# Overlapped stage borders, spare products and reordered outputs in a six-stage transformer kernel

### What is the reference?

```python
x = x + _L0_attn_ref(_layernorm(x), ...)              # one head of 64, causal
x = x + _L0_xattn_ref(_layernorm(x), ctx_1024, ...)   # 16 heads: self and context attention, gated
x = x + _L0_ffn_ref(_layernorm(x), ...)               # 256 -> 1024, butterfly, gelu, butterfly -> 256
x = x + _L1_attn_ref(_layernorm(x), ...)              # 16 heads of 16, rotary, causal at 112 tokens
x = x + _L1_xattn_ref(_layernorm(x), ctx_1024, ...)   # 16 heads over the context, q and k RMS-normed
x = x + _L1_ffn_ref(_layernorm(x), ...)               # fp4-rounded gated ffn, width 704
```

### What was edited?

At the end of stage one TensorE gets nine products with no reader (`spare`). The last group's four contractions of stage three are put one by one into rounds -2, -1 and 0 of stage four, each into a PSUM bank of its own, their norm behind round 0. In stage four the transposes of an element's output and its output product move ahead of the maxima's transposes and of the weighted sums, and go to `TURN4` instead of `SUM4`; ScalarE's copy `oT` and VectorE's addition move with them. Round 0 of stage five is put into rounds 16 and 17 of stage four, in banks that are free there. The rotary work space moves to a part of `big` outside the hidden values `hT`.

```diff
+            def spare(n):
+
+                for i in range(n):
+                    pe.matmul(PS[0:96, i % 2, 0:NK * T], ident[:, 0:96], xnT[:, i % 2, 0:NK * T], start=True, stop=True)
...
                 if ours(g):
                     scores(g)
+                else:
+                    spare(2)
                 if ours(g - 1):
                     weighted(g - 1)
+                if not ours(g):
+                    spare(2)
...
                 if ours(g - 1):
                     if g == 1:
                         pe.wait_ge(s("ld_a"), 16 * 4)
                     output(g - 1)
+            spare(5)
...
         def rounds(engine, body):
 
-            body(0, 1, True, False, False)
             body(1, 0, True, True, False)
             with engine.Fori(0, (B - 2) // 2, 1) as c:
...
+        def sums3(g, j):
+
+            return PO[0:T, j % 2, 0:D] if g + 1 < NG else (PS[0:T, j, 0:D] if j < 3 else PO[0:T, 0, 0:D])
...
+            def element(g, j):
+                for t in range(NHT):
+                    last = pe.matmul(sums3(g, j), hT[:, t, j * T:(j + 1) * T], f_down[:, t, :], start=t == 0, stop=t == NHT - 1)
+                last.then_inc(s("f_y"), 1)
...
-                contract(g)
+                if g + 1 < NG:
+                    contract(g)
+            pe.wait_ge(s("f_h"), NG * NHT)
+            return lambda j: element(NG - 1, j)
...
+            act.wait_ge(s("ld_m"), 16 * 4)
+            act.activation(mask4[:], mask_raw, ACT.Copy)
+            for g in range(4):
+                rows = slice(32 * g, 32 * g + 32)
+                last = act.activation(eye4[rows, :], ident[rows, rows], ACT.Copy)
+            last.then_inc(s("r_mask"), 1)
             with act.Fori(1, NG, 1) as g:
                 norm(g - 1)
                 hidden(g)
-            norm(NG - 1)
+            act.preload_act_table_set("natural_log_exp_and_others")
...
+                if g + 1 < NG:
+                    for j in range(G):
+                        add(g, j)
+            return lambda j: add(NG - 1, j)
...
         prob4 = big[0:T, at:at + H * T].rearrange("p (g j q) -> p g j q", g=4, j=4)
         at += H * T
-        turned4 = big[0:T, at:at + 2 * D]
-        at += 2 * D
-        rot = big[0:T, at:at + 4 * D].rearrange("p (w n) -> p w n", w=2)
-        at += 4 * D
         oT4 = big[:, at:at + 4 * T]
+        turned4 = big[0:T, NHT * G * T:NHT * G * T + 2 * D]
+        rot = big[0:T, 7040:7040 + 4 * D].rearrange("p (w n) -> p w n", w=2)
...
-        def rounds4(engine, body):
+        def rounds4(engine, body, behind_first):
 
 
             for r in range(-2, 4):
                 body(r, r % 2)
+                if r == 0:
+                    behind_first()
             with engine.Fori(0, (B - 6) // 2, 1) as c:
...
+        KEYS5, SQ5, VAL5 = (PT[:, 0, :], PS[:, 3, :]), (PS[:, 0, :], PS[:, 1, :]), PS[:, 2, :]
+
+        class First5:
...
+            def inputs(self):
+                self.pe.wait_ge(s("c_xs"), 1)
+                for k in range(KD):
+                    last = self.pe.transpose(MIX4[:, (KD + k) * T:(KD + k + 1) * T], xn[:, 0, k * 128:(k + 1) * 128], ident[0:T, 0:T])
+                last.then_inc(s("c_xtr"), 1)
+
+            def keys(self, m):
+                if m == 0:
+                    self.pe.wait_ge(s("ctx0"), 16 + 8 * B)
...
+            def queries(self, m):
+                self.pe.wait_ge(s("c_xnT"), 1)
+                for k in range(KD):
...
+            def scores(self):
+                self.pe.wait_ge(s("c_k"), 1)
...
+                self.pe.wait_ge(s("c_qm"), 1)
+                self.pe.wait_ge(s("c_ln"), 2)
+                self.pe.wait_ge(s("c_k"), 2)
+                self.pe.wait_ge(s("c_vals"), 1)
+                scores5(self.pe, *in5[0][0:2], 0)
+
+        def p4_tensor(pe, contract):
...
             def body(r, par):
+                if isinstance(r, int) and r in (-2, -1):
+                    contract(r + 2)
                 if has(r - 1):
                     at_least(pe, "r_shift", r)
                     masked(k4[1 - par], q4[1 - par], True).then_inc(s("r_st"), 1)
+                if isinstance(r, int) and r == B:
+                    pe.wait_ge(s("r_vals"), B)
+                    pe.wait_ge(s("r_xnT"), B)
+                    first.inputs()
+                    first.keys(0)
...
                     if not has(r):
                         pe.wait_ge(s("r_kt_out"), B)
+                        pe.wait_ge(s("r_x"), r - 2)
                     turned()
...
+                if isinstance(r, int) and r == B:
+                    first.queries(0)
+                if isinstance(r, int) and r == B + 1:
+                    first.squares(0)
+                if has(r - 2):
+                    at_least(pe, "r_o", (r - 2) * 2 + 2)
+                    at_least(pe, "r_vals", r + 1 if has(r) else B)
+                    for k in range(KD):
...
+                    last.then_inc(s("r_otr"), 1)
                 if has(r - 1):
...
                 if has(r):
+                    if isinstance(r, int) and r == 0:
+                        pe.wait_ge(s("f_x"), B - 1)
                     masked(q4[par], k4[par], False).then_inc(s("r_s"), 1)
+                if isinstance(r, int) and r == 0:
+                    contract(3)
+                if isinstance(r, int) and r == B:
+                    first.keys(1)
+                if isinstance(r, int) and r == B + 1:
+                    first.squares(1)
+                if has(r - 2):
...
+                    last.then_inc(s("r_op"), 1)
                 if has(r - 1):
-                    at_least(pe, "r_x", r - 2)
+                    at_least(pe, "r_oev", r - 1)
...
+                    if isinstance(r, int) and r == 1:
+                        pe.wait_ge(s("f_x"), B)
                     weighted(vals4[1 - par])
+                if isinstance(r, int) and r == B:
+                    first.queries(1)
+                if isinstance(r, int) and r == B + 1:
+                    first.values()
+                    first.scores()
                 if has(r + 1):
-                    at_least(pe, "r_oTc", r - 2)
+                    at_least(pe, "r_oTc", r - 1)
                     for k in range(KD):
...
-                if has(r - 2):
-                    at_least(pe, "r_o", (r - 2) * 2 + 2)
-                    at_least(pe, "r_vals", r + 2 if has(r + 1) else B)
...
-                    last.then_inc(s("r_otr"), 1)
...
+                if isinstance(r, int) and r == -1:
+                    contract(2)
                 if has(r + 1):
                     at_least(pe, "r_rope", (r + 1) * 2 + 2)
-                    at_least(pe, "r_o", (r - 2) * 2 + 2)
+                    at_least(pe, "r_x", r - 1)
...
-                if has(r - 2):
-                    at_least(pe, "r_oTc", r - 1)
-                    at_least(pe, "r_oev", r if has(r - 1) else B)
...
-                    last.then_inc(s("r_op"), 1)
...
+                if isinstance(r, int) and r == B + 1:
+                    squares5(act, 0, 1)
+                    norms5(act, 0, 0)
+                if has(r - 2):
+                    act.wait_ge(s("r_otr"), r - 1)
+                    act.activation(oT[:].rearrange("p k t -> p (k t)"), MIX4[:, 0:KD * T], ACT.Copy).then_inc(s("r_oTc"), 1)
                 if has(r - 1):
                     act.wait_ge(s("r_pv"), r)
                     act.activation(oT4, SUM4[:, 0:4 * T], ACT.Copy).then_inc(s("r_oev"), 1)
+                if isinstance(r, int) and r == B:
+                    squares5(act, 0, 0)
+                if isinstance(r, int) and r == B + 1:
+                    norms5(act, 0, 1)
...
-                if has(r - 2):
-                    act.wait_ge(s("r_otr"), r - 1)
-                    act.activation(oT[:].rearrange("p k t -> p (k t)"), MIX4[:, 0:KD * T], ACT.Copy).then_inc(s("r_oTc"), 1)
-                if has(r + 2):
...
+                if isinstance(r, int) and r == B:
+                    inputs5(v, 0)
+                if isinstance(r, int) and r in (-2, -1):
+                    add(r + 2)
+                if isinstance(r, int) and r == 0:
+                    add(2)
...
+                if isinstance(r, int) and r == 0:
+                    add(3)
+                if has(r - 2):
+                    v.wait_ge(s("r_op"), r - 1)
+                    v.tensor_tensor(X[:, r - 2, :], TURN4[0:T, 0:D], X[:, r - 2, :], ALU.add).then_inc(s("r_x"), 1)
...
+                if isinstance(r, int) and r == B + 1:
+                    scaled5(v, 0, 0, kT)
                 if has(r - 2):
-                    v.wait_ge(s("r_op"), r - 1)
-                    v.tensor_tensor(X[:, r - 2, :], SUM4[0:T, 0:D], X[:, r - 2, :], ALU.add).then_inc(s("r_x"), 1)
...
-            rounds4(v, body)
+
+            def last_norm():
+                v.wait_ge(s("f_x"), B)
+                v.memset(tick_v[:, 1:2], 0.0)
+                ln_vector(v, "r", lambda j: Xg[:, NG - 1, j, :], NG, G, dst=lambda j: xnallg[:, NG - 1, j, :])
+
```

(145 more changed lines are left out.)

36 lines of the change are left out of this document (8 added, 28 removed).

### What does the profiler show before the change?

The page is one execution under the profiler, slowest core; times in us unless marked ns, Lnnn a source line. Parts: engine busy times, 40 slices in busy tenths (PEclk is TensorE's granted clock), DMA queues, the critical chain, the costliest instruction groups (busy, mean ns, idle before and its releaser), DMA issues.

```text
span 1187.2 us, 30284 instructions
## 1 busy us (share of the span) xinstructions
PE 1084.5 (91%) x12194; PEld 763.6 (64%) x12194; DVE 698.5 (59%) x1708; ACT 568.4 (48%) x1020; POOL 437.5 (37%) x360
## 2 busy tenths in 40 slices
PE   5979999999999999799978888869999999889997
PEld 2645777777777777566645666646666666556664
DVE  5445566666666665347635666634555555557885
ACT  2453566655665565433314554436666666522221
POOL 5579999999999960111000000001111111000000
PEclk8958999999999999899989999989999999989998
DMA  7411212212211100300000000000000012000000
GB/s 194 155 54 71 98 55 81 84 53 92 84 63 69 61 0 2 115 1 1 1 1 2 2 0 0 1 1 28 27 26 26 27 31 70 12 1 1 23 14 27
DMA packets 25967, 49.03 MB, mean 41 GB/s; under 512 B 8775, under 2 KB 17668, under 8 KB 23348
## 3 DMA queue, kind: packets, MB, share of 16 engines
q1 hardware_dynamic: 22868, 27.02, 7.4%
q0 software_dynamic: 3040, 21.17, 4.7%
HBM read 44.51 MB, written 1.84 MB: 39 GB/s over the span
## 4 chain that ended last, share of the span: by engine, by line
PE 64%; issue 16%; DVE 15%; ACT 3%; POOL 1%; DMA 1%; SPq 0%; POOLq 0%; DVEq 0%; ACTq 0%
PE PS L564 6%; PE PS L557 5%; PE PO L581 4%; PE PS L1260 4%; PE PT L595 4%; PE PO L1273 4%; PE PT L1295 3%; DVE prob L1210 3%; PE PO L1314 3%; PE PT L613 3%; PE PT L1087 3%; PE PO L1308 2%; PE PS L1558 2%; PE PO L587 2%; DVE prob L793 2%
## 5 line engine op out<-in xcount | busy, mean ns | idle before, releaser
L793 DVE TENSOR_REDUCE prob<-PS 112x2 f32<-112x224 f32 (+1 forms) x256 | 158.4, 661 | 109.9 <-PE PS L564 94.6
L717 ACT ACTIVATE big<-PS 125x896 f32<-125x896 f32 x128 | 117.7, 920 | 118.0 <-PE PS L564 118.0
L557 PE MATMUL PS<-big,qm 32*112 32x487 f32 x512 | 140.9, 626 | 10.8 <-DVE prob L793 6.8
L564 PE MATMUL PS<-qm,big 32*125 32x112 f32 (+1 forms) x2048 | 140.9, 276 | 0.4 <-issue 0.4
L564 PEld LDWEIGHTS PS<-qm,big 32*125 32x125 f32 (+1 forms) x2048 | 118.3, 180 | 1.8 <-issue 1.7
L1372 ACT ACTIVATE big<-PS 125x1792 f32<-125x1792 f32 x48 | 79.6, 1658 | 32.5 <-PE PS L1260 32.5
L1466 POOL TENSOR_TENSOR qm<-qT,pmask 128x224 f32<-128x224 f32 x32 | 17.9, 559 | 203.8 <-DVE qT L1449 203.8
L229 POOL TENSOR_TENSOR tick_g<-tick_g 1x1 f32<-1x1 f32 x34 | 6.9, 203 | 224.0 <-PE PO L1120 130.3
L557 PEld LDWEIGHTS PS<-big,qm 32*112 32x112 f32 x512 | 36.2, 173 | 51.2 <-issue 35.0
L1692 POOL TENSOR_TENSOR m_raw<-f_up,f_down 128x1024 f32<-128x1024 f32 x20 | 59.3, 3017 | 7.8 <-DVE PO L324 7.8
L1692 POOL TENSOR_TENSOR m_raw<-m_raw,f_coef 128x1024 f32<-128x1024 f32 x20 | 60.1, 3004 | 0.0
(11 more groups left out here) (293 smaller groups left out, 2493.8 us busy)
## 6 DMA issues: line engine op xcount, KB each, us to landing
ctxT<-in_ctx SPq DMA_DIRECT2D x32, 375.0 KB, 3.0
f_down<-in_L_ffn_up_weights POOLq DMA_DIRECT2D x5, 1024.0 KB, 5.3
f_coef<-in_L_ffn_up_weights POOLq DMA_DIRECT2D x5, 1024.0 KB, 5.0
f_down<-in_L_ffn_down_weights POOLq DMA_DIRECT2D x5, 1024.0 KB, 4.9
f_coef<-in_L_ffn_down_weights POOLq DMA_DIRECT2D x5, 1024.0 KB, 4.8
f_up<-in_L_ffn_W_exp SPq DMA_DIRECT2D x1, 1024.0 KB, 6.7
f_turned<-in_L_ffn_W_con SPq DMA_DIRECT2D x1, 1024.0 KB, 5.2
X<-in_x SPq DMA_DIRECT2D x2, 448.0 KB, 4.3
```

The source lines that it names most:

```text
L557: last = pe.matmul(PS[0:T, g, 0:T + TC], q[rows, m, e, :], k[rows, m, e, :], start=True, stop=True)
L564: last = pe.matmul(PS[0:n, g, t * T:(t + 1) * T], ko[rows, m, e, lo:lo + n], qo[rows, m, e, :], start=True, stop=True)
L717: act.activation(prob2[:, e, g:g + 2, :, :].rearrange("p r c q -> p r (c q)"), PS[0:KT, g:g + 2, 0:NB2 * T], ACT.Exp).then_inc(s("x_probs" ...
L793: last = v.tensor_reduce(nm2[:, m, e, g:g + 2, 16 * (1 - e) + part], PS[0:T, g:g + 2, lo:hi], AX.X, ALU.max, negate=True)
```

### How fast was the old version?

| what | before |
|---|---|
| median of 3 runs | 1196.27 us (1179.79 to 1197.31) |
| profiled execution: time / span | 1189.29 us / 1187.2 us |
| mean granted TensorE clock | 0.966 |
| busy: PE, PEld, DVE, ACT, POOL | 1084.5, 763.6, 698.5, 568.4, 437.5 us |
| chain that ended last | PE 64%, issue 16%, DVE 15%, ACT 3% |
| DMA | 49.03 MB, mean 41 GB/s |

### What happened to the run time?

The edit saved 2.6% of the run time.

| what | before | after |
|---|---|---|
| median of 4 runs | 1196.12 us (1179.79 to 1197.31) | 1158.85 us (1156.52 to 1162.18) |
| ratio, 95% interval | 1 | 0.9738 (0.9681 to 0.9794) |
| profiled execution: time / span | 1189.29 / 1187.2 us | 1156.52 / 1154.6 us |
| mean granted TensorE clock | 0.966 | 0.984 |

The account below looks back on a forecast made before the run. TensorE was taken to bound the kernel, 1084.5 us busy of 1187.2. Gains of 5, 8, 6 and 7 sum to 26 us; 1196 less 26 is 1170, put at 1169, 8 times in 10 between 1153 and 1184.

Parts of the forecast that it names:

- Start of stage two: Stage two's start: about 9 us back if spare products hold TensorE's clock, nothing if it falls a little later; counted 5.
- Border of three and four: Between stages three and four: contractions go exactly into the waits of rounds -2 to 0; about 2 us stay; counted 8.
- Rounds of stage four: Stage four: output product moves ahead of the maxima wait, ScalarE's copies give half back; 0.45 a round over 14, 6 us.
- Border of four and five: Between stages four and five: 10.9 us idle; interleaving, with the chain of squares, norms and scaling left over, gives 7.
- The other side: Stage four's new order costs 0.8 us in each of 16 rounds, clock falls, borders gain half: about 1200 us.

### Why was the prediction right in its outcome and wrong in two sizes and a step?

The forecast was 1169 us, from four gains of 5, 8, 6 and 7 us. The kernel took 1158.85 us (1156.52 to 1162.18), for 1196.12 before: a ratio of 0.9738 (0.9681 to 0.9794). The main cause is that TensorE, which bounds the kernel, lost less time to waits and to a halved clock in four places, and the largest two are the clock at the start of stage two (10.8 us) and the interleaved border of stages four and five (9.0 us). Of 32.6 us between the profiled executions (the medians differ by 37.3, as the kernel before varies by 17 us from run to run), the new order of stage four gave 6.2, the border of three and four 5.5, and 1.1 lie behind all of it.

**Start of stage two: forecast 5 us, measured 10.8.** It was said that the clock's 30 us at 0.50 could give back 9 us if the spare products held it, and half of that was counted for the doubt. They held it: 1.00 from 55 us on, in the changed kernel and with the spares put alone into the kernel before. Stage two's first output product started at 140.8 us and not at 152.5, and with the spares (nine matrix products whose result nobody reads) taken out of the changed kernel the time rose by 11.3 us, to 1170.15. The waits for ScalarE and GpSimd that were to take 4 of the 13 us that full clock gives back took little: 11.7 us were there at the first output product, 10.8 at the end of stage three. The doubt was halved into the sum, where the outcome was one or the other: that is the term that was sized wrong. The Trainium skill says of the gate (page "TensorE: Matmul & The Clock Gate", section "What's actually happening") that "the default state is throttled, and activity releases the throttle". The trace agrees in so far as 5.7 us of spare work in and around waits of 1.42, 1.81 and 1.90 us left the clock at 1.00 for 0.50; but without it the clock stayed at 0.50 while TensorE was busy 25.75 of 30 us, so that being busy did not soon release it there.

**Border of three and four: forecast 8 us, measured 5.5; the step that failed.** It was said that stage three's last four contractions go exactly into the waits of stage four's first rounds, with about 2 us left. They do, once they run: of the 5.9 us that TensorE is idle in the border now, 3.5 are one wait that was not foreseen. But TensorE's program waits for VectorE's fills of ones ahead of all of stage four, and the contractions now stand behind that wait. VectorE does the fills only after its last rounding of weights, at 583.55 us, so that the first contraction waited 4.17 us and then ran at a clock of 0.67, 5.37 us for work that takes some 3.6 otherwise. With the two fills moved ahead the contraction started at 580.21 us, took 3.68, and the kernel took 1154.56 us, 4.3 less; the stretch from the last expansion to the end of stage four was 5.0 us shorter. So without that wait the border gives 10.5, more than the 8. The 5.5 are what the traces leave at a like clock: with the border alone put back the stretch grew by 7.0 us, of which 1.5 are a clock that stayed low longer, and the time by 9.9 us in the medians (1162.79 to 1175.87), of which the rest is not explained.

**Rounds of stage four: forecast 6 us, measured 6.2; the mechanism was right.** It was said that the output product fills the wait for the maxima, and that ScalarE's copies of the turned queries then end last and give half back. A round went from 10.25 to 9.87 us; the 16 waits for the maxima, 17.8 us, are down to 2 with 1.3 us, and 13 waits for those copies, 7.2 us, are new. With the new order alone in the kernel before the stretch was 6.2 us shorter, with the same 7.2 us of new waits. The gain of a round, 0.38 us, was less than the 0.45 forecast; over 16 rounds and not 14 it comes to the same sum.

**Border of four and five: forecast 7 us, measured 9.0.** It was said that round 0 of stage five, interleaved with stage four's last rounds, wins back 7 of 10.9 idle us. That was right: idle time fell from 10.9 to 3.6 us, by 7.3. The rest is a term that was put at nothing, the clock: busy time fell from 22.8 to 20.4 us, as the clock was 1.00 where the two parts had 0.95 and 0.82. Together 33.7 us became 24.0, 9.7 less, and 9.0 of these lie behind the last of stage four's turned scores. Round 0 of stage five put back behind stage four cost 13.2 us in the medians and 11.1 at the first scores, of which about 2 are a clock that fell further in that execution (0.77 for 0.95); with the border as before and the new order alone the same stretch was 8.7 us longer than in the changed kernel.

**The other side**, 1200 us by a new order that costs 0.8 us a round, did not occur: no new wait in the steady rounds is over 0.61 us.

The four gains, 26 us in sum, were short by 6.6 of the 32.6: 5.8 at the start of stage two, 2.0 at the border of four and five, 0.2 in the rounds and 1.1 behind them, less 2.5 at the border of three and four. That the medians differ by 4.7 us more than that is no step of the sum: the profiled execution of the kernel before was 7 us below its median, and the changed kernel's 2 us below its own.

### What carries over to other kernels?

Read the granted clock beside the busy time at every stage border: a stretch that looks 86% busy can be working at half rate, and filler products in waits of 1.4 to 1.9 us ahead of and at its start were worth 10.8 us here. When work is moved ahead across a stage border, go through the waits at the head of the next stage's program on that engine: a wait that was long fulfilled (here for two fills of 0.11 us) becomes the one that ends last. In a software pipeline, move a product into the engine's longest wait, then look which other engine's chain closes the round; here that kept 0.38 of the 1.04 us a round.

### What did the runs show of the hardware that was not expected?

The clock stayed at 0.50 for 30 us although TensorE was busy 25.75 of them in the kernel before, all of the last 15 included (80 to 95 us), and 26.36 with the spares taken out of the changed kernel; in the 10 us ahead of its fall no single wait was longer than 1.81 us. What would have released it sooner, and how many of the nine spare products are needed, was not tried.

The time of one program varies, and a part of that is likely how long the clock stays low behind a thin border. With the border of three and four as before, runs spread over 16.7 us (kernel before, 13 runs), 9.0 (spares alone, 10 runs) and 13.1 (that border out of the changed kernel, 4 runs); in the four kernels with the contractions interleaved they spread over 5.7, 2.4, 3.5 and 4.5 us (4 runs each). One trace caught the second projection at 3.41 us for 1.98. It is not the only place that varies: the stretch behind stage five's first scores took 382.7 to 387.0 us in eight traces, with a clock of 0.66 over 20 us between stages five and six in the two longest, and of 0.91 in the changed kernel. Which of the two makes the longest runs is not shown, as these have no trace.
